# Early-fusion transformer layer: the closing sum on VectorE, TensorE and ScalarE, its loads on two queues

### What is the reference?

```python
h = jnp.concatenate([tokenize(x), txt], axis=1)          # (32, 192, 128)
h = h + attention(layernorm(h))
xf = layernorm(h).reshape(-1, 128)                       # 6144 tokens
gate_vals, idx = jax.lax.top_k(xf @ router_w, 2); gates = softmax(gate_vals)
out = 0
for e in range(8):
    y = layernorm(xf + relu(xf @ w1[e] + b1[e]) @ w2[e] + b2[e], gamma[e], beta[e])
    out += sum(where(idx == e, gates, 0), -1)[:, None] * y
return h + out.reshape(h.shape)
```

### What was edited?

Pairs 3, 7, 11 and 15 are no longer summed by VectorE. ScalarE scales both choices' rows of such a pair (six instructions); TensorE adds `kept` and both sets in PSUM by three matmuls with the identity; ScalarE copies the sum from PSUM to SBUF, one pair later in its program (pair 15: at once). The first choices' rows are loaded by ScalarE's queue, the second choices' by SyncE's. The stores of a couple of pairs wait for VectorE's sums and the copies up to there.

```diff
+BY_PE = (3, 7, 11, 15)
+def summed(q):
+    n = sum(x <= q for x in BY_PE)
+    return q + 1 - n, n
 # SyncE
             for i, (q, n) in enumerate(PIECES):
                 at = q % GROUP * TILES
-                for w, dst in enumerate((y1, y2)):
-                    sp.dma_start(dst[q // GROUP][:, at:at + n * TILES, :], results[w, q // GROUP, :, at:at + n * TILES, :]
-                                 ).then_inc(c_in[i], 16)
+                sp.dma_start(y2[q // GROUP][:, at:at + n * TILES, :], results[1, q // GROUP, :, at:at + n * TILES, :]).then_inc(c_in[i], 16)
             for q in range(0, PAIRS, 2):
-                sp.wait_ge(c_sum, q + 2)
+                sp.wait_ge(c_sum, summed(q + 1)[0])
+                after(sp, c_copy, summed(q + 1)[1] - 1)
 # ScalarE
+            for i in range(4):
+                last = GRID - 1 - (GRID - 1 - i) % 4
+                act.wait_ge(ye_out[i], 16 * blocks_to(last, chunks(last) - 1, 4))
+            results = expert_d.rearrange("(w q p t) d -> w q p t d", w=2, p=P, t=GROUP * TILES)
+            for i, (q, n) in enumerate(PIECES):
+                at = q % GROUP * TILES
+                act.dma_start(y1[q // GROUP][:, at:at + n * TILES, :], results[0, q // GROUP, :, at:at + n * TILES, :]).then_inc(c_in[i], 16)
+
+            def copy_sums(q):
+                n = summed(q)[1]
+                act.wait_ge(c_prod, n)
+                act.activation(y2[q // GROUP][:, q % GROUP * TILES:(q % GROUP + 1) * TILES, :].rearrange("p t d -> p (t d)"),
+                               gen[n % 3][:, 0:COLS], ACT.Copy).then_inc(c_copy, 1)
+
             for q in range(PAIRS):
                 act.wait_ge(c_in[sum(q >= start for start, n in PIECES) - 1], 32)
-                first_y, at = y1[q // GROUP], q % GROUP * TILES
-                for k in range(TILES):
-                    ins = act.activation(first_y[:, at + k, :], first_y[:, at + k, :], ACT.Copy, scale=kept[q][:, k, D:D + 1])
-                ins.then_inc(c_first, 1)
+                at = q % GROUP * TILES
+                for w, y, signal in ((0, y1, c_first), (1, y2, c_both)):
+                    if w == 0 or q in BY_PE:
+                        rows = y[q // GROUP]
+                        for k in range(TILES):
+                            ins = act.activation(rows[:, at + k, :], rows[:, at + k, :], ACT.Copy, scale=kept[q][:, k, D + w:D + w + 1])
+                        ins.then_inc(signal, 1)
+                if q - 1 in BY_PE:
+                    copy_sums(q - 1)
+            if PAIRS - 1 in BY_PE:
+                copy_sums(PAIRS - 1)
             for q in range(LATE, PAIRS, 2):
-                act.wait_ge(c_sum, q + 2)
+                act.wait_ge(c_sum, summed(q + 1)[0])
+                after(act, c_copy, summed(q + 1)[1] - 1)
 ...
 # TensorE
+            for i, q in enumerate(BY_PE):
+                at = q % GROUP * TILES
+                b = gen[(i + 1) % 3][:, 0:COLS]
+                after(pe, c_copy, i - 3)
+                pe.matmul(b, ident[:, :], kept[q][:, :, 0:D], start=True, stop=False)
+                pe.wait_ge(c_first, q + 1)
+                pe.matmul(b, ident[:, :], y1[q // GROUP][:, at:at + TILES, :].rearrange("p t d -> p (t d)"), start=False, stop=False)
+                pe.wait_ge(c_both, i + 1)
+                pe.matmul(b, ident[:, :], y2[q // GROUP][:, at:at + TILES, :].rearrange("p t d -> p (t d)"), start=False, stop=True
+                          ).then_inc(c_prod, 1)
 # VectorE
-            for q in range(PAIRS):
+            for q in [q for q in range(PAIRS) if q not in BY_PE]:
 ...
-                dve.wait_ge(c_second, q + 1)
+                dve.wait_ge(c_second, summed(q)[0])
```

More of the change, by code:

```diff
@@ L352, in early_fusion @@
         b_first, b_dest, b_xb, b_zg, b_y = [sem(n) for n in ("b_first", "b_dest", "b_xb", "b_zg", "b_y")]
-        c_in, c_first, c_second, c_sum, c_out = sems("c_in", len(PIECES)), sem("c_first"), sem("c_second"), sem("c_sum"), sem("c_out")
+        c_in, c_first, c_second, c_sum, c_both, c_prod, c_copy, c_out = sems("c_in", len(PIECES)), sem("c_first"), sem("c_second"), sem("c_sum"), sem("c_both"), sem("c_prod"), sem("c_copy"), sem("c_out")
         block = ctx.enter_context(nc.Block())
```

### Where does the old version spend its time?

The page is one execution under the profiler, slowest core; times in us unless marked ns, Lnnn a source line. Parts: engine busy times, 40 slices in busy tenths (PEclk is TensorE's granted clock), DMA queues, the critical chain, the costliest instruction groups (busy, mean ns, idle before and its releaser), DMA issues.

```text
span 589.0 us, 15180 instructions
## 1 busy us (share of the span) xinstructions
PE 464.0 (79%) x4392; PEld 363.9 (62%) x4392; DVE 445.0 (76%) x1760; ACT 341.6 (58%) x791; POOL 310.5 (53%) x446
## 2 busy tenths in 40 slices
PE   3679767788948788879878789899999999997300
PEld 3456334555624465556535579898999999997300
DVE  5866766987835588878868747999888888888477
ACT  4475555766734576667746544665555555555263
POOL 2531111567762267575875785777755555555300
PEclk9999787998976799879979879999999999999855
DMA  5156645535275332231321473899998888879198
GB/s 166 46 165 181 137 123 133 129 108 132 81 163 124 94 110 69 55 108 58 118 76 30 144 268 99 266 268 285 326 275 267 262 264 266 272 242 327 40 382 233
DMA packets 77731, 101.47 MB, mean 172 GB/s; under 512 B 14334, under 2 KB 61729, under 8 KB 77650
## 3 DMA queue, kind: packets, MB, share of 16 engines
q1 hardware_dynamic: 70082, 87.05, 51.1%
q0 software_dynamic: 6416, 12.93, 6.2%
q10 hardware_dynamic: 1152, 0.52, 0.4%
HBM read 74.31 MB, written 32.28 MB: 181 GB/s over the span
## 4 chain that ended last, share of the span: by engine, by line
PE 27%; DVE 11%; issue 8%; POOL 5%; DMA 4%; SPq 3%; ACT 2%; POOLq 0%; DVEq 0%; ACTq 0%
PE sbk L883 10%; PE mbk L895 5%; PE avb L895 5%; POOL sorted_d L1555 2%; DMA xn<-sorted_d 2%; PE mbk L873 1%; DVE pexs L1361 1%; PE avb L803 1%; DMA stk<-expert_d 1%; PE avb L806 1%; DVE stk L1452 1%; DVE pexs L1331 1%; DVE stat L1367 1%; SPq L403 1%; PE sbk L788 1%
## 5 line engine op out<-in xcount | busy, mean ns | idle before, releaser
L1569 POOL DMA_INDIRECT expert_d<-pexs,dest x103 | 105.9, 1028 | 68.4 <-DVE pexs L1361 46.5
L1075 DVE TENSOR_REDUCE mx<-mbk 128x4 f32<-128x768 f32 x96 | 91.2, 950 | 48.2 <-PE mbk L761 47.6
L1555 POOL DMA_INDIRECT sorted_d<-pay,slot x96 | 96.7, 1008 | 37.3 <-issue 25.6
L580 ACT ACTIVATE pexs<-sbk 128x768 f32<-128x768 f32 x96 | 77.5, 808 | 34.8 <-PE sbk L788 33.8
L883 PE MATMUL sbk<-pexs,stk 128*128 128x256 f32 (+1 forms) x304 | 68.6, 369 | 0.0
L621 ACT ACTIVATE pexs<-sbk,stk 128x256 f32<-128x256 f32 (+1 forms) x152 | 59.1, 455 | 16.0 <-PE sbk L883 15.9
L761 PE MATMUL mbk<-stk 48*64 48x192 f16 (+1 forms) x512 | 35.5, 263 | 34.2 <-DMA stk<-stack_d 18.6
L883 PEld LDWEIGHTS sbk<-pexs,stk 128*128 128x128 f32 x304 | 53.2, 195 | 5.5
L788 PE MATMUL sbk<-stk 49*64 49x192 f16 (+1 forms) x512 | 35.9, 267 | 16.2 <-ACT pexs L580 8.4
L761 PEld LDWEIGHTS mbk<-stk 48*64 48x64 f16 (+1 forms) x512 | 13.6, 102 | 56.6 <-issue 34.7
L1518 POOL TENSOR_TENSOR kept<-h,lnb 128x384 f32<-128x384 f32 x16 | 16.0, 1001 | 53.2 <-DVE h L1050 53.0
(11 more groups left out here) (237 smaller groups left out, 1128.1 us busy)
## 6 DMA issues: line engine op xcount, KB each, us to landing
stk<-pack_d SPq DMA_DIRECT2D x38, 706.5 KB
pexs<-pack_d SPq DMA_DIRECT2D x18, 706.5 KB
stk<-stack_d SPq DMA_DIRECT2D x64, 144.0 KB, 3.2
xn<-sorted_d SPq DMA_DIRECT2D x47, 132.0 KB
stack_d<-kq SPq DMA_DIRECT2D x16, 384.0 KB
pack_d<-in_w SPq DMA_DIRECT2D x16, 256.0 KB
stack_d<-kq SPq DMA_DIRECT2D x16, 192.0 KB
stk<-expert_d SPq DMA_DIRECT2D x6, 384.0 KB, 5.9
```

Source lines behind the costliest of these rows:

```text
L580: act.activation(pex[p % 2][m][:, :, :], sbk[:, :, 0:COLS], ACT.Exp, scale=0.25).then_inc(a_pex, 1)
L1075: dve.tensor_reduce(dst, mbk[:, :, 0:COLS].rearrange("p h (c s) -> p h c s", c=2), AX.X, ALU.max).then_inc(d_mx, 1)
L1555: pool.indirect_dma_start(sorted_d[:, :], bass.IndirectOffsetOnAxis(ap=slot[p % 6][:, 2 * k + w:2 * k + w + 1], axis=0), pay[p % 6][:, k, ...
L1569: pool.indirect_dma_start(expert_d[:, :], bass.IndirectOffsetOnAxis(ap=dest[fin % 6][:, k:k + 1], axis=0), ye[fin % 4][:, k, :], None, bou ...
```

### How fast was the old version?

| | before |
|---|---|
| median of 3 runs (lowest, highest) | 590.22 us (589.29, 595.94) |
| profiled execution, own time | 591.08 us |
| its span | 589.0 us |
| busy in the span: PE, DVE, ACT, POOL | 464.0, 445.0, 341.6, 310.5 us |
| mean granted TensorE clock | 0.905 |
| scatter of the last block's last rows begins | 554.99 us |
| first load of the closing stage is issued | 557.14 us |

### What was predicted before the run?

ScalarE was taken as the new limit: done at 585.7 us, stores issued until 590.7 us, span ending 2.5 us later at 593.2 us, 4.2 us later than before; added to the 590.22 us median, 594.4 us, range 590.3 to 597.5 us.

### What happened to the run time?

The edit cost 0.89% of the run time.

| | before | after |
|---|---|---|
| median (lowest, highest) of 42 runs each | 593.28 us (585.25, 598.82) | 597.54 us (590.32, 604.56) |
| ratio after / before | | 1.0089, 95% interval 1.0067 to 1.0111 |
| profiled execution: span, own time | 589.0, 591.08 us | 599.4, 601.37 us |
| start of the last scatter | 554.99 us | 560.09 us |
| from there to the end of the span | 34.0 us | 39.3 us |

By the ratio the change costs 0.9%, about 5.3 us (0.0089 x 593.28). Executions of either kernel fall into faster and slower ones: the ratio compares the faster ones alone, the medians are over all of them (they differ by 4.26 us), and the profiled execution of after is one of the slower. The median of before is 3.06 us above the one in the first table, which rested on three runs.

The account below looks back on a forecast made before the run.

Parts of the forecast that it names:

- VectorE set the pace, and taking four pairs from it frees 5.5 us of its work: After 557 us: VectorE sets the pace at 1.38 us a pair; taking four of sixteen pairs removes 5.5 us.
- The second load queue brings little: Closing stage: loads leave from two queues, but the transfer engines are full, so little is expected; no size given.
- ScalarE becomes the limit: Closing stage from 564.8 us: ScalarE takes the work and is done at 585.7 us, no sooner than VectorE was.
- ScalarE waits about 0.15 us at each of the four copies, and 1.0 us more for the last pair: ScalarE's copies from PSUM: 0.49 us plus about 0.15 us waiting each, 2.6 us; last pair's uncovered TensorE latency, 1.0 us.
- ScalarE's scaling: ScalarE, pairs 2 to 15: three tiles in 0.96 us; fourteen first choices 13.5 us, four second choices 3.8 us.
- Its eight stores stand behind all of that, 0.62 us each: End of ScalarE's program: eight stores issued in a row after its other work, 0.62 us each, until 590.7 us.
- the base: Whole kernel: the median of 590.22 us, to which the forecast growth was added.
- a growth of 4.2 us: End of the span: 593.2 us, 2.5 us after the last store issue, 4.2 us later than before.

### Why was the prediction right in its direction and wrong in its size?

The main cause of the 0.9% loss: ScalarE's instruction stream became the path that sets the end, because it waits inside that stream for TensorE's sums, copies them, and only then issues its eight stores. With only the copies moved to VectorE the kernel took 0.9999 times the time of before (0.9963 to 1.0035), against 1.0089 with the change.

- **VectorE set the pace, and taking four pairs from it frees 5.5 us of its work: right, and in the end worth nothing.** In the changed kernel it waited for ScalarE after nearly every pair TensorE had. With the copies moved to VectorE the sums were done 1.5 us sooner, counted from pair 2, than with only the load queues split (19.4 against 20.9 us), but from there to the end it took 1.3 us longer, and the closing stage took 33.5 us against 33.4 us.
- **The second load queue brings little: right.** Alone it gave a ratio of 1.0004 (0.9964 to 1.0045).
- **ScalarE becomes the limit: right.** Taking the copies, and the waits before them, out of its program removed the loss (0.9999, as above). The split load queues are not the cause: with all loads back on one queue and the three-engine sums kept, the kernel took 1.0144 times the time of before (1.0067 to 1.0222).
- **ScalarE waits about 0.15 us at each of the four copies, and 1.0 us more for the last pair: this step failed.** The trace shows 1.26, 1.26, 1.09 and 1.57 us, 5.2 us in all where I had 1.6 us. The 0.15 us rested on no row, and for the last pair I read 0.23 us, the mean of a group of mostly 256-column matmul instructions, as the cost of one matmul. That group counts 304 instructions, but only 152 activations read their results: a float32 matmul stands in the trace as two, so one cost about 0.45 us, and by the same scaling 384 columns at half clock are 1.4 us (an estimate) instead of 0.7 us. The closing stage shows it directly: each matmul is "x2", 1.49 us at a granted clock of 0.50. For pairs 3, 7 and 11 parts of two of them are not hidden: the one over the first choices' rows can start only when those are scaled and ends about 0.7 us after the second choices' rows are, and then the last one runs, with only one pair's scaling (0.9 us) to cover it all. For pair 15 nothing covers the last one, 1.48 us. With the copies another pair later in its program the three covered waits fell from 3.6 to 0.8 us and the stretch from pair 2 to the last copy from 23.0 to 21.1 us. The Trainium skill, "FP8 and Floating Point Precision", section "TensorE Precision Notes", says that a true float32 product takes four passes through the array. The trace agrees: at a granted clock of 0.50 (1.2 GHz) the matmul behind the one at 572.84 us began 1.28 us later, at 574.12 us, and 1.28 us for 384 columns is 4.0 cycles per column.
- **ScalarE's scaling was sized a little too high**: 3.60 us for four sets of three tiles (0.90 us each) where I had 0.96 us. That gave back about 1.1 us (18 sets) of the missing 3.6 us of waits. That leaves 2.5 us more than forecast for this stretch, and it was 2.1 us; the other 0.4 us are mostly overlaps: ScalarE's next instruction begins about 0.1 us before the copy ahead of it ends (574.75 against 574.85 us). From pair 2 to the last copy I had 20.9 us, and it was 23.0 us.
- **Its eight stores stand behind all of that, 0.62 us each: right.** They were issued in a row of 5.45 us, 0.68 us each, and the part behind the last sum grew from 3.8 to 6.9 us; I had 7.5 us. That the row stands there because of the waits and copies is shown by the run with the copies on VectorE, where ScalarE issued four of the eight before 578.2 us, amid the last scalings, and that part was 4.9 us. Giving all stores to SyncE did not shorten it (7.3 us, and 8.1 us with later copies too): SyncE then had a row of its own, eight and nine stores behind the last copy.
- **The total: the base failed too.** I had a growth of 4.2 us, and in the traced stage it was 5.3 us: 2.1 us too little in the middle, and 1.0 us back from the other two parts (0.4 and 0.6 us). The medians of all runs lie only 4.26 us apart, and that their growth meets mine so closely is luck, since the waits in it were too small by 3.6 us and other terms too large. To the growth I added a median of three runs, 590.22 us, where 42 runs gave 593.28 us. This base is 3.06 of the 3.1 us between the forecast 594.4 us and the measured 597.54 us, and it put the measured time just over the upper bound of 597.5 us. A kernel whose runs spread over 585 to 599 us needed a wider range on its base alone.

Open: how the extra scaling would count by itself if ScalarE had no stores, and what the stage would be with TensorE at full clock throughout. Neither was tried. The waits and the copies were taken out of ScalarE's program only together; that the waits by themselves lie on the path rests on the one trace with later copies.

### What carries over to other kernels?

Work handed to another engine must be priced with the waits that it puts into that engine's in-order stream: here 2.0 us of copies came with 5.2 us of waiting, and everything behind them in the program, the stores too, was late. Let the engine that was relieved take the result back, since it has the slack; the same sums with the copies on VectorE cost nothing, though they brought nothing either (0.9999). And when stores are moved off a late queue, count what the receiving queue already issues: at about 0.65 us a store, SyncE, with all 32, had eight or nine left when the last sum was there.

### What did the runs show of the hardware?

Instructions that issue transfers are a resource like an engine: 0.6 to 0.7 us each on SyncE and on ScalarE, in rows of eight and more with hardly a gap, while the transfers' share of the 16 DMA engines was already down to 0.47.

TensorE's clock in this stage was not the same from run to run. A pair of float32 instructions of 384 columns took 1.49 us at a granted clock of 0.50 (1.2 GHz) and 0.91 us where it was 1.00 (2.4 GHz), as here in the run with all stores on SyncE:

```profile
570.00:575.00 5.00, 2.43 (x6) 0.97 (x6) 4.23 (x13) 4.87 (x17) 0.00 (x0) 1.00 1.05 379
...
570.63 0.91 PE L996 MATMUL gen<-stk,ident 128*128 128x384 f32 x2 [1.92 <-ACT stk L695]
```

In that run TensorE had idled for 14.4 us before its first closing sum and then worked on that pair's sums at half clock, until this stretch. In the changed kernel the same sums of pair 7 still ran at half clock, and ScalarE waited 1.26 us for them; in this run it waited for no more than about 0.1 us.
